# Second attention: four banks for scores by query and three by key, first rows in parts from two queues, unread products

### What does this kernel compute?

```python
def _L0_attn_b_ref(x, qkv_w, qkv_b, out_w, out_b):
    B, T, C, H = ...            # H = 16 heads of D = 16 features
    qkv = x @ qkv_w.T + qkv_b
    qkv = qkv.reshape(b, t, 3, H, D)
    q, k, v = ...               # by head
    q = _rope(q)                # x * [sin, cos] of the position
    k = _rope(k)
    scores = jnp.einsum('bhqd,bhkd->bhqk', q, k) / np.sqrt(D)
    scores = jnp.where(causal, scores, -jnp.inf)
    attn = jax.nn.softmax(scores, axis=-1)
    out = jnp.einsum('bhqk,bhkd->bqhd', attn, v).reshape(b, t, c)
    return out @ out_w.T + out_b

x = x + _L0_attn_a_ref(_layernorm(x, axis=-1), ...)
x = x + _L0_ffn_ref(_layernorm(x, axis=-1), ...)
x = x + _L0_attn_b_ref(_layernorm(x, axis=-1), ...)
x = x + _L0_ffn_ref(_layernorm(x, axis=-1), ...)
```

### What was edited?

- The query ring has four banks (0 to 3) and the keys three (4 to 6). A pair of key jobs therefore waits for an exponential one nearer to it. Of the three pairs of key jobs in a step, the second moves behind the next pair of heads' first scores by query, so that they are spread over the step.
- The two masks of a pair of query jobs wait for their banks one by one.
- The rows of the first pair of heads are sent as each part is ready, from SyncE's and ScalarE's queues; before, the first of them waited for both high parts.
- The third value projection goes ahead of the first scores.
- GpSimd's subtraction of the second half waits for the first pair's shifts; its additions of the bias rows are spread over the first four pairs of heads. ScalarE's first exponential, and with it the table, goes ahead of the second value copy. The combination for the next image moves one step earlier.
- Unread products: 3, 3 and 6 in the first step, 4 and 5 near the end, 16 in place of 13 after the last projection.

```diff
--- before.py
+++ after.py
@@ -54,7 +54,9 @@
 NJ = 6
 NQ = NT // 2
 NSL = 4
-HIGH_ROWS = ((0, slice(0, 2), 0), (1, slice(1, 2), 0), (2, slice(0, 1), 0))
+NQB = 4
+NKB = 3
+HIGH_ROWS = ((2, slice(0, 1), 0), (0, slice(0, 2), 0), (1, slice(1, 2), 0))
 LOW_ROWS = ((1, slice(0, 1), 1), (2, slice(1, 2), 1))
 PASSES = ((0, 0), (1, 0), (0, 1))
 
@@ -525,8 +527,14 @@
                     sp.wait_ge(s_pl, 2 * b + 2)
                     sp.wait_ge(s_k, b * (NT * NJ) + (tau - NSL + 1) * NJ)
                     edges_stacked(tau % NSL)
-                for g, ops, part in HIGH_ROWS + (LOW_ROWS if tau else ()):
+                for g, ops, part in HIGH_ROWS + LOW_ROWS:
                     sp.dma_start(*rows_pair(tau, g, ops, part)).then_inc(l_st[tau % NSL], 16)
+
+            def first_stacked(b):
+
+                for semaphore, count, i in ((s_bh, 4 * b + 1, 0), (s_bh, 4 * b + 2, 1), (s_bl, 2 * b + 2, 4)):
+                    sp.wait_ge(semaphore, count)
+                    sp.dma_start(*rows_pair(0, *(HIGH_ROWS + LOW_ROWS)[i])).then_inc(l_st[0], 16)
 
             def blocks_in(f):
 
@@ -581,9 +589,7 @@
                 sp.wait_ge(s_dn, ST * (B + b))
                 for i in range(NSL):
                     edges_stacked(i)
-                sp.wait_ge(s_bh, 4 * b + 2)
-                rows_stacked(b, 0)
-                sp.wait_ge(s_bl, 2 * b + 2)
+                first_stacked(b)
                 for tau in range(1, 4):
                     rows_stacked(b, tau)
                 if 1 <= b < B - 1:
@@ -685,14 +691,12 @@
                     rows_out(B + b - 1)
                 else:
                     pool.wait_ge(s_rowb, 2)
+                pool.wait_ge(s_sh, b * (2 * NT) + 2)
                 for op in range(2):
                     pool.wait_ge(s_bh, 4 * b + 2 + op + 1)
                     nc.gpsimd.tensor_tensor(xt[:, 1, op, :], qk[:, 2 * op + 1, :], xt[:, 0, op, :].bitcast(F32),
                                             ALU.subtract).then_inc(s_pl, 1)
                 pool.wait_ge(s_tok, 4 * ln_b(b) + 4)
-                for t in range(T):
-                    i = nc.gpsimd.tensor_tensor(x_of(b)[:, t, :], x_of(b)[:, t, :], rowb[:, 1, :], ALU.add)
-                i.then_inc(s_xb, 1)
                 for tau in range(NT):
                     for y in range(0, NJ, 2):
                         pool.wait_ge(s_e, b * (NT * NJ) + tau * NJ + y + 2)
@@ -700,8 +704,12 @@
                             ins = nc.gpsimd.affine_select(part, part, [[0, n] for n in part.shape[1:-1]] + [[1, P]], ALU.is_ge,
                                                           0.0, 0, -1)
                         ins.then_inc(s_ms, 1)
-                    if b + 1 < B and tau >= 4:
-                        combined(b + 1, tau - 4)
+                    if tau < T:
+                        ins = nc.gpsimd.tensor_tensor(x_of(b)[:, tau, :], x_of(b)[:, tau, :], rowb[:, 1, :], ALU.add)
+                    if tau == T - 1:
+                        ins.then_inc(s_xb, 1)
+                    if b + 1 < B and 3 <= tau < 7:
+                        combined(b + 1, tau - 3)
 
             nc.gpsimd.memset(zeros, 0.0).then_inc(p_zero, 1)
             nc.gpsimd.memset(kflat[:, 0:L], 1.0).then_inc(p_zero, 1)
@@ -898,7 +906,7 @@
                     if tau == 1 and y == 0:
                         act.wait_ge(s_pl, 2 * b + 2)
                     a, c, n = slot(y)
-                    nc.scalar.activation(probs_at(tau, a)[:, c:c + n], bank[:, 3 + (tau * NJ + y) % 4, 0:n], ACT.Exp,
+                    nc.scalar.activation(probs_at(tau, a)[:, c:c + n], bank[:, NQB + (tau * NJ + y) % NKB, 0:n], ACT.Exp,
                                          scale=DK ** -0.5).then_inc(s_e, 1)
 
                 def weighted(b, i):
@@ -919,14 +927,16 @@
 
                     k = RING_AT["half", half]
                     act.wait_ge(s_x, b * NR + k + 1)
-                    nc.scalar.copy(xt[:, 0, half, :], bank[:, k % 3, :]).then_inc(s_th, 1)
+                    nc.scalar.copy(xt[:, 0, half, :], bank[:, k % NQB, :]).then_inc(s_th, 1)
 
                 half_high(0)
-                act.wait_ge(s_bl, 2 * b + 2)
-                for g, ops, part in LOW_ROWS:
-                    nc.scalar.dma_start(*rows_pair(0, g, ops, part)).then_inc(l_st[0], 16)
-                for i in range(2):
-                    v_out(i)
+                act.wait_ge(s_bh, 4 * b + 2)
+                nc.scalar.dma_start(*rows_pair(0, *HIGH_ROWS[2])).then_inc(l_st[0], 16)
+                act.wait_ge(s_bl, 2 * b + 1)
+                nc.scalar.dma_start(*rows_pair(0, *LOW_ROWS[0])).then_inc(l_st[0], 16)
+                v_out(0)
+                nc.scalar.activation(spare[:, :], cst[:, C_ONE:C_ONE + 1], ACT.Exp)
+                v_out(1)
                 half_high(1)
                 for t in range(1, NT + 1):
                     if t >= 3 and t % 2:
@@ -938,8 +948,8 @@
                         turned_high(0)
                     for y in (4, 5):
                         exponentials(t - 1, y)
-                    if b + 1 < B and t in (4, 5, 6, 7):
-                        weighted(b + 1, t - 4)
+                    if b + 1 < B and t in (3, 4, 5, 6):
+                        weighted(b + 1, t - 3)
                 raw_out(NQ - 1)
                 turned_high(1)
 
@@ -1419,7 +1429,7 @@
                     qk_out(1, op)
                 for job in ORDER:
                     k = RING_AT[job]
-                    src = bank[:, k % 3, :]
+                    src = bank[:, k % NQB, :]
                     dve.wait_ge(s_x, b * NR + k + 1)
                     if job[0] == "shift":
                         shift_out(job[1], src)
@@ -1817,28 +1827,32 @@
                 def ring(job):
 
                     k = RING_AT[job]
-                    if k >= 3:
-                        wait_read(ORDER[k - 3])
-                    return k % 3
-
-                def turned_shifts(tau):
+                    if k >= NQB:
+                        wait_read(ORDER[k - NQB])
+                    return k % NQB
+
+                def turned_shifts(tau, before=0):
 
                     o = ring(("shift", tau))
+                    unread(o, before)
                     pe.wait_ge(s_sh, b * (2 * NT) + 2 * (tau + 1))
                     for t in range(T):
                         ins = nc.tensor.matmul(bank[:, o, t * P:(t + 1) * P], shifts[:, t, :], ident,
                                                start=True, stop=True, is_transpose=True)
                     ins.then_inc(s_x, 1)
 
-                def scores_by_query(tau, n):
-
-                    o = [ring(("scores", tau, n + a)) for a in range(2)]
+                def scores_by_query(tau, n, between=0):
+
                     if n == 0:
                         pe.wait_ge(l_st[tau % NSL], st_done(b, tau))
                     if tau == n == 0:
                         pe.wait_ge(s_rx, 2 * (B + b))
-                    for a in range(2):
-                        masks(o[a], diagonals(QUERY_JOBS[n + a]))
+                        pe.wait_ge(s_qb, 4 * b + 2)
+                    o = [ring(("scores", tau, n))]
+                    unread(o[0], between)
+                    masks(o[0], diagonals(QUERY_JOBS[n]))
+                    o.append(ring(("scores", tau, n + 1)))
+                    masks(o[1], diagonals(QUERY_JOBS[n + 1]))
                     for i in range(len(QUERY_JOBS[n])):
                         for a in range(2):
                             _, qt, c = QUERY_JOBS[n + a][i]
@@ -1886,9 +1900,9 @@
                 def scores_by_key(tau, y):
 
                     g = tau * NJ + y
-                    o = [3 + (g + a) % 4 for a in range(2)]
-                    if g >= 4:
-                        pe.wait_ge(s_e, b * (NT * NJ) + g - 2)
+                    o = [NQB + (g + a) % NKB for a in range(2)]
+                    if g + 1 >= NKB:
+                        pe.wait_ge(s_e, b * (NT * NJ) + g - NKB + 2)
                     if y == 0:
                         wait_read(("shift", tau))
                     if g == 0:
@@ -1928,41 +1942,48 @@
                 v_projected(0)
                 for op in range(2):
                     qk_projected(1, op)
+                v_projected(2)
                 scores_by_query(0, 0)
-                v_projected(2)
                 for t in range(NT + 3):
+                    odd = t in OUTPUTS_AT
+                    r = (t - 3) // 2
                     if t < NT:
                         scores_by_query(t, 2)
                     if t == 0:
                         v_projected(3)
-                    if t in OUTPUTS_AT:
-                        products_b(OUTPUTS_AT.index(t), 2)
+                    if odd:
+                        products_b(r, 2)
                     if t < NT:
-                        scores_by_query(t, 4)
-                    if t in OUTPUTS_AT:
-                        products_b(OUTPUTS_AT.index(t), 4)
+                        scores_by_query(t, 4, 3 if t == 0 else 0)
+                    if odd:
```

(20 more changed lines are left out.)

### Where does the old version spend its time?

The page is one execution under the profiler, slowest core; times in us unless marked ns, Lnnn a source line. Parts: engine busy times, 40 slices in busy tenths (PEclk is TensorE's granted clock), DMA queues, the critical chain, the costliest instruction groups (busy, mean ns, idle before and its releaser), DMA issues.

```text
span 985.5 us, 16841 instructions
## 1 busy us (share of the span) xinstructions
PE 836.6 (85%) x5641; PEld 612.5 (62%) x5641; DVE 594.6 (60%) x1742; ACT 369.9 (38%) x848; POOL 302.7 (31%) x365
## 2 busy tenths in 40 slices
PE   6979979989986999987879788888878888899990
PEld 6858758758654889754447544664447444679880
DVE  5657667667554566347637664576646674565555
ACT  4226236135121555303444335333534343245540
POOL 2142333323413334303231524142233321323430
PEclk9999999999988999976889677986789589799995
DMA  9998002004003333214200630053103210234327
GB/s 286 301 278 238 22 1 87 1 1 140 1 1 119 94 112 116 70 65 128 66 1 3 212 86 1 1 150 119 33 1 100 68 49 1 86 104 119 110 87 261
DMA packets 61323, 91.58 MB, mean 93 GB/s; under 512 B 7992, under 2 KB 45880, under 8 KB 61240
## 3 DMA queue, kind: packets, MB, share of 16 engines
q1 hardware_dynamic: 54040, 71.23, 25.2%
q0 software_dynamic: 6816, 18.75, 5.8%
q10 hardware_dynamic: 384, 0.52, 0.2%
HBM read 36.60 MB, written 41.29 MB: 79 GB/s over the span
## 4 chain that ended last, share of the span: by engine, by line
PE 56%; DVE 16%; issue 10%; POOL 7%; ACT 6%; DMA 4%; SPq 1%; ACTq 0%; POOLq 0%; DVEq 0%
PE bank L1507 13%; PE bank L1921 5%; PE bank L1846 4%; PE bank L1742 4%; POOL ytd L657 4%; PE bank L1693 4%; PE bank L1762 3%; PE bank L1901 3%; PE bank L1810 3%; PE bank L1555 3%; PE bank L1592 2%; POOL sc L641 2%; PE bank L1829 2%; DVE mx L1373 2%; DVE st L969 1%
## 5 line engine op out<-in xcount | busy, mean ns | idle before, releaser
L657 POOL DMA_INDIRECT ytd<-ys,ydest x78 | 75.0, 962 | 136.5 <-ACT ys L858 133.4
L629 POOL DMA_INDIRECT xsd<-xf,sidx x64 | 65.2, 1019 | 118.4 <-DVE sidx L1088 84.1
L1742 PE MATMUL bank<-w_ex,xT 128*128 x468 | 96.6, 342 | 3.2 <-DVE xT L1310 1.5
L1507 PE MATMUL bank<-xt,w_sg 128*128 128x512 f32 x288 | 81.6, 440 | 4.6 <-ACT xt L740 4.6
L1742 PEld LDWEIGHTS bank<-w_ex,xT 128*128 128x128 f32 x468 | 74.8, 192 | 9.0 <-issue 8.2
L1762 PE MATMUL bank<-w_ex,hT 88*128 x468 | 75.9, 298 | 2.8 <-ACT hT L851 2.2
L641 POOL TENSOR_TENSOR sc<-ve,cst 128x16 f32<-128x16 f32 x16 | 46.4, 2903 | 98.7 <-DVE ve L1214 97.8
L1507 PEld LDWEIGHTS bank<-xt,w_sg 128*128 128x128 f32 x288 | 59.4, 213 | 21.1 <-ACT xt L740 5.6
L1527 PE MATMUL bank<-ident 128*128 128x512 bf16 x295 | 70.0, 380 | 0.0
L1762 PEld LDWEIGHTS bank<-w_ex,hT 88*128 88x128 f32 x468 | 60.6, 190 | 11.4 <-issue 10.0
L1810 PE MATMUL bank<-ident,neg 128*128 128x128 bf16 (+1 forms) x192 | 36.4, 280 | 29.7 <-DVE mx L1376 15.0
(11 more groups left out here) (218 smaller groups left out, 1854.5 us busy)
## 6 DMA issues: line engine op xcount, KB each, us to landing
xsd<-rowb SPq DMA_DIRECT2D x3, 5590.0 KB, 46.7
xg<-xsd SPq DMA_DIRECT2D x78, 130.0 KB, 2.2
yg<-ytd SPq DMA_DIRECT2D x8, 1024.0 KB, 6.1
big<-edge SPq DMA_DIRECT2D x32, 128.0 KB, 2.8
big<-xt SPq DMA_DIRECT2D x64, 64.0 KB, 2.1
big<-ks SPq DMA_DIRECT2D x56, 64.0 KB, 2.1
xd<-xb SPq DMA_DIRECT2D x6, 512.0 KB, 3.1
ex_raw<-in_gu_t SPq DMA_DIRECT2D x16, 176.0 KB, 5.8
```

What stands on the lines that cost most here:

```text
L629: pool.indirect_dma_start(xsd, bass.IndirectOffsetOnAxis(sidx[:, n % 2, j, t:t + 1], 0), xf[:, t, :], None).then_inc(l_sc, 16)
L657: pool.indirect_dma_start(ytd, bass.IndirectOffsetOnAxis(ydest[:, j:j + 1], 0), ys[:, j % NYS, :], None).then_inc(l_ys[j % NYS], 16)
L1507: ins = nc.tensor.matmul(dst, weight(a, k), xt[:, c, k, :], start=(n == 0), stop=(n == 3 * KD - 1))
L1742: ins = nc.tensor.matmul(bank[:, 2 + j % 2, 0:2 * I], xT[:, j % 2, a, k, :], w_ex[:, bass.ds(w + (c * KD + k) * 2 * I, 2 * I)], start=(n = ...
```

### How long did it take before?

| | before |
|---|---|
| time, median of 3 runs | 983.93 us (982.38 to 986.41) |
| profiled execution, its own time | 987.21 us |
| its span in the trace | 985.5 us |
| mean granted TensorE clock | 0.892 |
| busy: PE, PE weight loads | 836.6 us (85%), 612.5 us (62%) |
| busy: DVE, ACT, POOL | 594.6, 369.9, 302.7 us |
| unread products (L1527) | 295, mean 380 ns |
| chain that ended last | PE 56%, DVE 16%, issue 10%, POOL 7%, ACT 6%, DMA 4% |

### What did the forecast say?

Neither TensorE nor VectorE is full; the longest wait inside each pair of heads sets the time. Terms sum to 4.8 us an image, 19 over four, less about 1: 984 - 18 = 966 us; predicted 967, between 953 and 981.

### Did it help?

New time over old: 0.9495, so faster.

| | before | changed |
|---|---|---|
| time, median | 984.69 us (982.38 to 986.41) | 933.42 us (931.01 to 940.80) |
| ratio, 95% interval | | 0.9495 (0.9446 to 0.9544) |
| profiled span | 985.5 us | 939.1 us |
| mean granted TensorE clock | 0.892 | 0.949 |
| busy: PE, DVE, ACT, POOL | 836.6, 594.6, 369.9, 302.7 us | 823.7, 586.7, 374.7, 303.0 us |

The kernel became 51 us faster, where 17 us were forecast. The median of before is that of the runs beside the changed kernel. The profiled execution of the changed kernel took 940.8 us and was the slowest of its executions; the others took 931.0 to 935.5 us with a mean granted clock of 0.958 to 0.967.

A forecast was written before the change was run, and what follows sets the result against it.

The forecast's parts named there:

- The fourth query bank and the three key banks: Second attention: a fourth bank ends the 3.5 us wait for the second maximum; tighter key banks retake over half, 1.5 us saved.
- The low clock of the first pairs of heads: About 20 us an image at the lower clock: 1.5 us recovered, less about 1.5 us for late-running unread products.
- GpSimd's subtraction across two small VectorE operations: First pair of each image: delaying the subtraction cuts 2.2 us to about 0.4; 1.5 us an image counted.
- The head: Start of each image: value projection fills TensorE's wait for first rows, last row issued earlier; 1.8 us an image saved.
- The unread products: Added products in each image: with shorter gaps they recover 1.5 us of clock, and cost about 1.5 us running late.
- The strongest way to the other side: Clock falls anyway, 24 unread products an image run on the path: 6 us an image lost, about 1008 us; slower 0.08.

### Why the direction was right and the size a third of the measured one

The kernel went from 984.7 to 933.4 us, a gain of 51 us where 17 were forecast. The main cause is the new bank split (four banks for scores by query, three for scores by key) together with the second key pair moved behind the next pair of heads' first scores. Those two alone took the kernel from 988.0 to 963.3 us, which is half of the gain: 25 us, or 16 to 34 us by the interval of the ratio. Neither does it by itself. As a ratio to the kernel before, both together gave 0.974, the split without the move 0.996, and the move without the split 1.003.

In what follows an image is cut at the points where VectorE negates the maxima of a pair of heads. The head of an image runs from its first queries and keys to the first such point, the three steps behind it are the early ones, and the four after these the late ones. Ratios are to the kernel before, and sums are over four images in one traced execution of each kernel.

**The fourth query bank and the three key banks, forecast as 1.5 us an image (6 us); measured 25 us with the moved pair.** This is the step that failed. The prediction saw the right wait, 15.0 us over the four images for the second maximum's bank, and took over half of it back for the tighter key banks. It got three things wrong.

- The price of the key banks is a matter of order. With the split alone, TensorE waited 29.1 us for exponentials where it had waited 7.7 us, and the gain was only about 4 us. With the second key pair moved as well it waited 8.5 us. The diff had that move; the prediction charged for the tighter banks instead of following it.
- The ring of three tied the turned shifts to the bank of the turned half, three jobs back. In the last step of the second image the shifts were ready at 598.64 us and TensorE turned them at 601.35 us, after ScalarE and VectorE had read the half; it was idle for the last 0.97 us of that. This wait came to 5.0 us over four images, and no term of the sum named it. With four banks the shifts do not wait for the half, and the scores behind them wait 1.8 us for it.
- The low clock was counted only where it cost nothing net. In the late steps, where the prediction looked for none, the granted clock was 0.88, 0.73, 0.83 and 0.88 in the four images; with banks and key order alone it was 1.00 in all four. With the same number of products, TensorE's idle time in the late steps fell from 18.9 to 10.9 us and its busy time from 100.2 to 87.3 us. So of the 21 us that the late steps gained, 8 are idle time and 13 are products that ran faster. Banks and key order gave all 21.

The clock also shows inside one program. In the kernel with the split alone, the last step took 9.14 us in an image with clock 0.62 and 6.32 us in one with 1.00. The Trainium skill, "TensorE: Matmul & The Clock Gate", section "A second HAM failure mode: psum-queue depth-cycling", tells of a kernel whose TensorE idles briefly between groups while it cycles through PSUM banks, so that its clock swings between its two levels. The trace agrees: in the first image of the kernel before, the seven steps from the first maxima on had mean granted clocks of 0.63, 0.50, 0.71, 1.00, 0.76, 1.00 and 0.82.

The low clock of the first pairs of heads, which the prediction put at about 20 us an image and priced at nothing net, was a second term of the wrong size. The early steps fell from 88.3 to 71.5 us in all, while the clock over them rose from 0.56 to 0.62 in the four images before to 0.72 in three images and 0.99 in the fourth. TensorE's idle time in them fell from 15.5 to 3.6 us, part of it filled by the added unread products. The 17 us hold shorter waits as well as the clock, and the two were not separated.

**GpSimd's subtraction across two small VectorE operations, forecast as 1.5 us an image (6 us); measured about 9 us in one place and 3 us in another, neither clear of the noise.** Added to banks and key order, the later subtraction and the spread bias additions took the ratio from 0.974 to 0.966 (the intervals overlap), and the early steps from 80.6 to 72.2 us. Put back in the changed kernel, the old order gave 0.952 against 0.950. There TensorE hardly waited for the slow operations, since it had the six unread products in front of the shifts until then. The effect on the operations themselves is as the prediction had it: they took 1.00 and 1.18 us beside the subtraction and 0.17 us each without it. The Trainium skill, "SBUF — State Buffer", section "Who interferes with whom", says that a VectorE instruction with two SBUF inputs contends with a GpSimd instruction that reads SBUF. The second operation is one (it reads the maxima and the first shift column), and its 1.18 against 0.17 us agree.

**The head, forecast as 1.8 us an image (7 us); measured 22 us with what follows from it.** With banks, key order and GpSimd's order in place, putting the third value projection into the wait for the first rows gave about 8 us (0.966 to 0.958, intervals just touching). The remaining steps, rows in parts from two queues, the table load ahead and the combination one step earlier, gave 14 us more together (0.958 to 0.944, without the added unread products); which of them did it stays open. The heads fell by 4 and 6 us in these two stages, 10 where 7 were forecast; most of the rest lies in the early steps, which fell by 6 and 4 us. With the value projection ahead, the three early steps took 14.6 us in the two images that kept 1.00, and 18.1 and 18.8 us in those at 0.60 and 0.54. The prediction priced the gap by its own length and left out what the steps behind it cost at the lower clock. What makes the clock hold in one image and not in the next was not settled.

In the changed kernel itself, with the added unread products, the heads fell only from 52.4 to 49.0 us. In the second image the first pair's last row was issued 4.2 us after the first bias operation instead of 5.1, but the first scores began 8.1 us after it instead of 7.9; the head gained in the other images. The forecast had taken 1.8 us from each of the four images, though TensorE waited only 1.0 us for the rows of the first.

**The unread products, forecast to give back what they cost; the times of the changed kernel do not contradict it.** Without the added ones it ran at 0.944 of the time before, with them at 0.950, and the intervals overlap. In the traces the heads were 49.0 us with them and 44.1 without, the tails 64.9 and 68.0 us. Alone on the kernel before they were worth 11 us, with the clock over the early steps of the second image at 0.89 instead of 0.61. So what they give depends on the gaps that they find.

**The strongest way to the other side, the clock falling all the same with the unread products on the path (1008 us), did not come.** Half of its condition did: the clock fell in the early steps of three of four images, and six of the unread products, 1.47 us, ran ahead of the first shifts though these were ready. But the 21 us of the late steps and the 17 us of the early ones were far more than that cost.

### What carries over to other kernels?

When a fixed number of buffers is split anew between two users, walk the order of both rings: the bank that one side gives up is free only if its work is spread so that the reader keeps pace. Here one half of the change gave about 4 us and the other none, and both together 25 us. And when TensorE's granted clock swings inside a stage, price a removed wait by the steps behind it at the other clock, not by its own length; look for such stretches in all windows of the stage, not only behind the longest wait.

### What the hardware did that was not expected

The clock can settle differently in like stretches of one execution: early steps of 14.6 us at 1.00 and 18.8 us at 0.54 in one kernel, a last step of 6.32 and 9.14 us in another. Unread products gave 11 us in the kernel before, with its open gaps, and nothing measurable in the changed one, where the gaps were smaller.
